# Expert slots: order of gelus, token copy and weight splits, and two loads moved

**Trace summary.** How to read it: one execution, slowest core, us unless ns; L and a number is a source line. 1 busy time by engine, 2 the same in 40 slices (tenths; PEclk the granted TensorE clock), 3 DMA queues, 4 the chain that set the end, 5 groups by cost and what they waited for, 6 DMA issues and landing times. The chain is left out here.

```text
span 839.0 us, 11283 instructions
## 1 busy us (share of the span) xinstructions
PE 717.5 (86%) x4144; PEld 396.4 (47%) x4144; DVE 539.6 (64%) x768; ACT 359.9 (43%) x647; POOL 98.5 (12%) x107
## 2 busy tenths in 40 slices
PE   4680679895999886889989898999979999999995
PEld 3360132441333351322223445645868787888872
DVE  4578989949868769897254176445244646556484
ACT  3356013564534465434675324032235646455460
POOL 2514020110020101050101000210000000000004
PEclk9876597997999987999999799999989999999998
DMA  4016411046006036306900000290298999999945
GB/s 117 15 39 147 99 35 38 0 129 128 1 1 101 0 110 106 115 1 101 363 14 1 1 9 1 76 355 3 76 368 296 383 342 375 352 360 358 371 146 159
DMA packets 111457, 119.42 MB, mean 142 GB/s; under 512 B 59245, under 2 KB 103801, under 8 KB 111417
## 3 DMA queue, kind: packets, MB, share of 16 engines
q1 hardware_dynamic: 109401, 112.80, 43.0%
q0 software_dynamic: 2016, 6.10, 2.1%
HBM read 92.43 MB, written 13.86 MB: 127 GB/s over the span
## 5 line engine op out<-in xcount | busy, mean ns | idle before, releaser
L1301 ACT ACTIVATE prob_T<-S 128x512 f32<-128x512 f32 x192 | 104.6, 598 | 126.6 <-PE S L884 126.4
L1523 DVE SCALAR_TENSOR_TENSOR w_lo<-stage,w_hi 128x1536 f16<-128x1536 f32 x48 | 84.2, 1754 | 93.0 <-ACT w_hi L1273 93.0
L1499 DVE TENSOR_REDUCE row_max<-AUX 128x1 f32<-128x512 f32 x192 | 121.1, 683 | 23.8 <-PE AUX L866 23.4
L884 PE MATMUL S<-stack_q,stack_k 128*128 128x512 f16 x384 | 106.0, 400 | 12.2 <-ACT prob_T L1301 12.2
L866 PE MATMUL AUX<-stack_k,stack_q 128*128 128x512 f16 x192 | 73.9, 440 | 48.3 <-issue 25.9
L1273 ACT ACTIVATE w_hi<-stage 128x1536 f16<-128x1536 f32 x48 | 71.6, 1491 | 101.3 <-DMA stage<-in_L_ffn_W 97.5
L1414 DVE SCALAR_TENSOR_TENSOR conv<-image,taps,conv 128x1024 f32<-128x1024 f32 x72 | 98.6, 1370 | 15.3 <-ACT conv L1189 13.1
L884 PEld LDWEIGHTS S<-stack_q,stack_k 128*128 128x128 f16 x384 | 34.2, 101 | 92.6 <-ACT prob_T L1301 38.7
L1071 PE MATMUL S<-sx_T,w 128*128 128x128 f32 x576 | 69.0, 283 | 6.4 <-ACT sx_T L1346 6.3
L866 PEld LDWEIGHTS AUX<-stack_k,stack_q 128*128 128x128 f16 x192 | 17.7, 100 | 117.2 <-issue 55.9
L1071 PEld LDWEIGHTS S<-sx_T,w 128*128 128x128 f32 x576 | 67.6, 198 | 8.8 <-ACT sx_T L1346 8.7
(11 more groups left out here) (234 smaller groups left out, 1002.6 us busy)
## 6 DMA issues: line engine op xcount, KB each, us to landing
w<-in_L_ffn_W SPq DMA_DIRECT2D x48, 768.0 KB, 6.7
stage<-in_L_ffn_W SPq DMA_DIRECT2D x48, 768.0 KB, 10.8
rel_rows<-rel_or_w SPq DMA_DIRECT2D x12, 392.0 KB, 2.5
rel_or_w<-rel_rows SPq DMA_DIRECT2D x24, 128.0 KB, 3.1
b_s<-in_L_ffn_b SPq DMA_DIRECT2D x16, 192.0 KB, 9.1
slot_in<-bp_row SPq DMA_DIRECT2D x15, 192.0 KB, 6.6
normed_or_o<-slot_in SPq DMA_DIRECT2D x15, 192.0 KB, 9.9
slot_out<-normed_or_o POOLq DMA_DIRECT2D x14, 192.0 KB, 5.7
```

Source lines behind the costliest of these rows:

```text
L884: mm = nc.tensor.matmul(S[:, u % SB, :], k[:, r, t * P:(t + 1) * P], q[:, r, h * HALF:(h + 1) * HALF], start=(k is not stack_k2), stop=(k ...
L1301: nc.scalar.activation(prob_T[:, N % PROBS, j, :], S[:, u % SB, :], ACT.Exp).then_inc(probs_ready, 1)
L1499: nc.vector.tensor_reduce(row_max[:, r, t, h:h + 1], AUX[b][:, :], AX.X, ALU.max).then_inc(aux_done[b], 1)
L1523: nc.vector.scalar_tensor_tensor(to, src, W_SCALE, high, ALU.mult, ALU.subtract).then_inc(signal, 1)
```

**Timings so far.**

- time, median of 3 runs (us): 835.25 (834.56 to 835.88)
- profiled execution's own time / its span (us): 840.75 / 839.0
- TensorE busy: 717.5 us, 86%
- VectorE busy: 539.6 us, 64%
- ScalarE busy: 359.9 us, 43%
- mean granted TensorE clock: 0.924
- all DMA, mean over the span: 142 GB/s
- ScalarE idle before the splits of W2, for the loads of `stage`: 97.5 us

**Computes.**

```python
route_prob = softmax(xt @ Ws + bs)            # 9 experts, xt: 1024 x 384
p, routes = max(route_prob), argmax(route_prob)
h = gelu(einsum('td,edf->tef', xt, W1) + b1)  # W1: 9 x 384 x 1536
out = einsum('tef,efd->ted', h, W2) + b2      # W2: 9 x 1536 x 384
common, sel = out[:, 0, :], out[t, routes[t], :]
final = where(routes == 0, common * (p / p), p * sel + (1 - p) * common)
```

**Patch.** In each slot step ScalarE first does the three gelus and the token copy, and then waits for slot_full and does the three W2 splits; VectorE does its three hidden splits and then its three W2 splits. SyncE loads W2 of slots 0 and 1 ahead of the loop, and in the loop tokens, W1 and W2 of the same slot. The bias b2 of all nine experts is loaded once, broadcast to all partitions (13.8 KB in each), in place of one row of 1.5 KB for each slot, and VectorE loads the expert's number into a register to address it.

```diff
--- before.py
+++ after.py
@@ -260,7 +260,6 @@
         hl = sf("hl", [P, NF, HALF], F16)
         gelu = sf("gelu", [P, GELUS, HALF])
         b1_s = sf("b1_s", [P, 2, NF])
-        b2_s = sf("b2_s", [P, 2, D])
         sx_T = sf("sx_T", [P, 2, KD, P])
 
         x_tok, y_tok = normed[:, HT:HT + 2, :], normed[:, HT + 2:HT + 4, :]
@@ -289,6 +288,7 @@
         slot_cmp = sf("slot_cmp", [P, SLOTS + 1, E])
         slot_e = sf("slot_e", [P, SLOTS + 1])
         slot_id = sf("slot_id", [P, SLOTS + 1], I32)
+        b2_rows = sf("b2_rows", [P, E * D])
         ffn.close()
 
 
@@ -338,7 +338,7 @@
         w2_loaded = [sem(f"w2_loaded{j}") for j in range(3)]
         w1_hi_split, w1_lo_split = sem("w1_hi_split"), sem("w1_lo_split")
         w2_hi_split, w2_lo_split = sem("w2_hi_split"), sem("w2_lo_split")
-        b2_loaded = [sem(f"b2_loaded{b}") for b in range(2)]
+        b2_loaded = sem("b2_loaded")
         h_full, gelu_done, h_split = sem("h_full"), sem("gelu_done"), sem("h_split")
         com_full, com_read = sem("com_full"), sem("com_read")
         x_tok_loaded = [sem(f"x_tok_loaded{b}") for b in range(2)]
@@ -543,18 +543,9 @@
             for s in range(SLOTS):
                 sp.dma_start(slot_in[s * P:(s + 1) * P, :], zeros[:, :]).then_inc(zero_rows, 16)
             sp.wait_ge(heads_done, 2 * NG)
-            sp.dma_start(b2_s[:, 0, :], b2_dram[0:1, :].partition_broadcast(P)).then_inc(b2_loaded[0], 16)
+            sp.dma_start(b2_rows[:, :], b2_dram.rearrange("(o e) d -> o (e d)", o=1).partition_broadcast(P)).then_inc(b2_loaded, 16)
 
             sp.wait_ge(routed, 1)
-
-            def load_b2(s, e):
-
-                if s == 1:
-                    sp.wait_ge(com_read, NT + 1)
-                elif s >= 2:
-                    sp.wait_ge(y_written, s)
-                buf = (s + 1) % 2
-                sp.dma_start(b2_s[:, buf, :], b2_dram[bass.ds(e, 1), :].partition_broadcast(P)).then_inc(b2_loaded[buf], 16)
 
             def load_x(s):
                 if s >= 2:
@@ -584,13 +575,13 @@
             sp.wait_ge(scattered, 16 * NT)
             load_x(0)
             load_x(1)
-            for s in range(SLOTS):
+            load_slot_w2(0)
+            load_slot_w2(1)
+            for s in range(2, SLOTS):
+                experts.append(sp.value_load(slot_id[0:1, s:s + 1], min_val=0, max_val=E - 1))
+                load_x(s)
+                load_slot_w1(s)
                 load_slot_w2(s)
-                if s + 2 < SLOTS:
-                    experts.append(sp.value_load(slot_id[0:1, s + 2:s + 3], min_val=0, max_val=E - 1))
-                    load_x(s + 2)
-                    load_slot_w1(s + 2)
-                load_b2(s, experts[s])
             for t in range(NT):
                 sp.wait_ge(combined, t + 1)
                 sp.dma_start(out_dram[:, t, :], x[:, t, :]).then_inc(out_stored, 16)
@@ -1368,13 +1359,15 @@
 
             def step_of_slots(s, b):
 
-                act.wait_ge(slot_full, s + 1)
                 act.wait_ge(b1_ready, s + 2)
                 for nb in range(NB):
-                    split_w2(s + 2, b, nb)
                     hidden(s + 1, 1 - b, nb)
                 if not isinstance(s, int) or s + 2 < SLOTS:
                     turned(s + 2, b)
+
+                act.wait_ge(slot_full, s + 1)
+                for j in range(3):
+                    split_w2(s + 2, b, j)
 
             steps(act, step_of_slots)
 
@@ -1679,13 +1672,13 @@
             def common_out(tile):
                 t = tile % HT
                 dve.wait_ge(com_full, tile + 1)
-                nc.vector.scalar_tensor_tensor(mixed[:, :], com_banks[t][:, 0:D], 1.0 / (W_SCALE * H_SCALE), b2_s[:, 0, :],
+                nc.vector.scalar_tensor_tensor(mixed[:, :], com_banks[t][:, 0:D], 1.0 / (W_SCALE * H_SCALE), b2_rows[:, 0:D],
                                                ALU.mult, ALU.add).then_inc(com_read, 1)
                 dve.wait_ge(com_read, tile + 2)
                 step(nc.vector.scalar_tensor_tensor(x[:, tile, :], mixed[:, :], c_com[:, tile:tile + 1], x[:, tile, :],
                                                     ALU.mult, ALU.add))
 
-            dve.wait_ge(b2_loaded[0], 16)
+            dve.wait_ge(b2_loaded, 16)
             for t in range(HT):
                 common_out(t)
             for n in range(NF, 2 * NF):
@@ -1703,13 +1696,13 @@
                              gelu[:, (nb + b) % 2, :].rearrange("p (f t) -> p f t", f=FB), slot_h_split)
 
             def outputs(s, b):
-                buf = 1 - b
+                e = dve.value_load(slot_id[0:1, bass.ds(s, 1)] if not isinstance(s, int) else slot_id[0:1, s:s + 1],
+                                   min_val=0, max_val=E - 1)
                 dve.wait_ge(slot_full, s + 2)
 
-                dve.wait_ge(b2_loaded[buf], 8 * (s + 1 - buf) + 16)
                 dve.wait_ge(slot_stored[b], 8 * (s - b) + 16)
-                nc.vector.scalar_tensor_tensor(y_tok[:, b, :], slot_out_bank[:, 0:D], 1.0 / (W_SCALE * H_SCALE), b2_s[:, buf, :],
-                                               ALU.mult, ALU.add).then_inc(y_written, 1)
+                nc.vector.scalar_tensor_tensor(y_tok[:, b, :], slot_out_bank[:, 0:D], 1.0 / (W_SCALE * H_SCALE),
+                                               b2_rows[:, bass.ds(e * D, D)], ALU.mult, ALU.add).then_inc(y_written, 1)
 
             for nb in range(NB):
                 hidden(0, 0, nb)
```

**Forecast.** In the slots TensorE (14.46 of 14.50 us) and the DMA (share 1.02) were taken as nearly full, the fill as looser. Gains 5.2 + 2.3 + 5.5 less 2.0 made 11.0 us, thus 824.3; predicted 824.5 us, range 819 to 831.

**After the run.** New time over old: 1.0048, so close to no change.

| | before | changed |
|---|---|---|
| time, median (us) | 837.17 (834.56 to 841.19, 15 runs) | 841.86 (839.07 to 844.38, 15 runs) |
| ratio to before | | 1.0048, 95% interval 1.0033 to 1.0063 |
| profiled execution's own time / its span (us) | 840.75 / 839.0 | 839.55 / 837.9 |
| mean granted TensorE clock | 0.924 | 0.933 |
| TensorE waiting for tokens before it turns them | none listed | 12.3 us, 12 times |

The account below looks back on a forecast made before the run.

Parts of the forecast that it names:

- Later the token wait goes: Expert slots: TensorE's wait for copied tokens goes, 0.3 to 0.7 us in each of ten slots, 5.5 us in all.
- The strongest way to the other side: Slots: splits behind gelus free the stage 2.5 us later, second matrices land late; period 15.3 us, 838 us; slower 0.06.
- The first stall goes and the slow matrix behind it speeds up: Fill, slot 2: moving the load into idle DMA time removes TensorE's 5.2 us stall and regains 2.3 us of its matrix.
- Something is given back at the end: Kernel's end: last splits start after last gelus and end some 2 us after TensorE is ready; costs 2.0 us.
- The single bias load in idle time and the register load in VectorE's slack: Bias b2: the single large load falls where the queue is idle, VectorE's register load in its slack; no cost counted.
- TensorE's own work is near 14.2 us a slot: Expert slots: TensorE's own work put near 14.2 us a slot, the basis for the estimated token-wait gain.

**Why the prediction was wrong.**

Forecast was 824.5 us, 11 us below the 835.25 us then known for before, with 0.89 for faster; measured were 841.86 us and slower by 0.5%.

**Main cause.** SyncE issues all loads in the order of its program. The new program puts W2 of slot s ahead of the tokens and W1 of slot s+1, and W2 waits there until VectorE's last weight split has freed `stage`. The other half of the change moves just those splits to the end of the step, behind the gelus and the token copy. So tokens and W1 are held up behind a load that is wanted later than they are, and a ring closes, a chain of waits that comes back to its own start once a slot: splits, W2 issue, token load (6.9 us), turning, copy, next splits, 15.54 us around, where TensorE needs 14.2. With W2 issued behind tokens and W1 of the next slot, as in the loop before, and everything else of the change kept, the kernel took 824.9 us, 17 us less than the changed kernel. With only the tokens issued ahead of W2 it took 834.57 us, as W1 still came late (its last part landed at 749.34 us, and TensorE's matrix started on it at 749.47), and with only the token copy put back behind the splits 836.73 us. With the engines' order alone it took 824.57 us, with the loads alone 826.04 us: the loss is in the combination.

Point by point:

- *The step that failed: "Later the token wait goes", 5.5 us from ten slots at 14.2 us each.* The wait for the copied tokens went, but a wait for the token load took its place, 12.3 us in twelve slots. In place of -5.5 us the slots from 5 to 14 brought +6.7 us (14.71 to 15.46 us each). I treated the load queue as a matter of bandwidth, bytes against 370 GB/s, and compared the new program only for when W2 gets issued, never for what stands behind it and until when. The size of that term was not far off: with W2 issued behind tokens and W1, so that the ring was gone, the same slots brought -4.5 us.
- *The strongest way to the other side* named a period of 15.3 us and 838 us. It had late weight splits free `stage` 2.5 us later, the full DMA queue land each W2 (the "second matrix" of a slot) too late, and the period grow. The splits did come later, by 5.3 us against the kernel with only the loads moved, and the period was near (15.46 us), but that by luck: no W2 landed too late (ScalarE waited 3.0 us in all for them, 97.5 us before) and the DMA was less full, 0.92 against 0.99. The loads that came late were those behind it.
- *The first stall goes and the slow matrix behind it speeds up, 7.5 us.* TensorE's stall of 5.21 us before the matrix of slot 2 went and that matrix runs in 8.20 us instead of 10.97. What slots 0 to 5 kept of it is 5.3 us, as the ring already takes its share there; with W2 behind tokens and W1 these slots gained 9.4 us, 2 more than the term. The forecast gave this gain to both halves together, but each earns it alone: the slots from 0 to 5 take 66.4 us with only the engines' order changed, 66.3 with only the loads changed and 66.3 with both and W2 issued behind tokens and W1, against 75.8 before. In all three TensorE then runs at its own 14.2 us a slot, so there is nothing left that the second half could add.
- *Something is given back at the end, 2.0 us.* TensorE waits 2.40 us for the last split, as forecast, but then needs 7.70 us for its last products, which take 6.0 us before the change, so the stretch from the last matrix to the last output grows from 20.9 to 24.3 us. Of these 3.4 us the gather afterwards gives 2.4 back: VectorE no longer waits for gathered rows. Net +1.0 us.
- *The single bias load in idle time and the register load in VectorE's slack.* Right: the kernels that carry both took 824.9 and 826.04 us, the one that carries neither 824.57 us.
- *TensorE's own work is near 14.2 us a slot.* Right: 14.18 to 14.22 us in three kernels.

In the changed kernel's trace SyncE takes 0.37 us to issue one part of W2, beside 8.7 us in which it stood before the wait for `stage` between two slots (666.55 to 675.25 us); what matters in this case is where a wait stands in its program. The Trainium skill, DMA: Bandwidth & Descriptors, "Issuing engines are not separate DMA queues", says that loads started by different engines run on the same 16 DMA engines, and that starting them from several saves only the sequencer's issue time. No run here issued the loads from another engine.

**What to carry to other kernels.**

In this kernel one program issued the loads for several buffers, and each load held up those written behind it. In such a program a load holds up everything written behind it until its own buffer is free; so write down for each load what frees its buffer and when it is wanted, and put the one that is freed last behind the ones that are wanted first. Two changes that each gain may share such a slack: one here moved a load forward onto a signal, the other moved that signal back, so cost them together, by following one full round of waits, before adding their gains. Here the DMA share and TensorE's busy time fell together (0.99 to 0.92, and 113.8 to 107.9 us of 116), which spoke for a ring and against bandwidth as the limit. And a stall that two changes each remove is gained once: after either of them TensorE was full at 14.2 us a slot.

**What the runs showed of the hardware.**

After the wait of 2.40 us for the last split, TensorE's products ran slower in the changed kernel:

```profile
817.29 0.32 PE L983 MATMUL DEN<-w_hi,hh 128*128 128x384 f16 x1 [2.40 <-DVE w_lo L1516]
...
817.99 0.53 PE L983 MATMUL DEN<-w_hi,hh 128*128 128x384 f16 x1
818.31 0.53 PE L983 MATMUL DEN<-w_hi,hl 128*128 128x384 f16 x1
```

They start 0.32 us apart, against 0.16 us for the same products before the change, and the granted clock from 818 to 820 us is 0.50: the lower of the clock's two levels (1.2 instead of 2.4 GHz). TensorE had been busy at a granted clock of 1.00 up to the wait. In the changed kernel with the tokens issued ahead of W2 the last output came equally late behind its predecessor (7.94 us of VectorE's idle time). In the kernels with only the engines' order changed, with W2 issued behind tokens and W1, and with the token copy behind the splits, the same wait of 2.4 us was followed by 6.15 to 6.3 us. So this wait was followed in two kernels by about 1.7 us of loss at the lower clock and in three not; what decides it stays open.
